# One full-size matmul beside each early maximum of the second cross-attention, in place of two beside the later ones

**Profiler page.** The page is one execution under the profiler, slowest core; times in us unless marked ns, Lnnn a source line. Parts: engine busy times, 40 slices in busy tenths (PEclk is TensorE's granted clock), DMA queues, the critical chain, the costliest instruction groups (busy, mean ns, idle before and its releaser), DMA issues.

```text
span 2788.1 us, 36792 instructions
## 1 busy us (share of the span) xinstructions
PE 2578.4 (92%) x13794; PEld 1534.7 (55%) x13798; DVE 1468.7 (53%) x3205; ACT 1128.5 (40%) x1614; POOL 1075.2 (39%) x727
## 2 busy tenths in 40 slices
PE   5786999999999999998899999958999999989997
PEld 3333555556566655664566666636443444468886
DVE  3444555555555555554533333347577887555545
ACT  3544344444444444443122221223187777731111
POOL 4667366765765666665000000052233232110001
PEclk8997899999999999998799999979899999989998
DMA  2001100000000000000899999720001000000000
GB/s 105 8 11 34 37 12 12 27 26 12 27 12 20 18 12 12 20 7 19 325 385 387 384 386 385 286 57 6 26 18 28 20 20 12 14 20 23 18 23 33
DMA packets 61346, 228.96 MB, mean 82 GB/s; under 512 B 17624, under 2 KB 31600, under 8 KB 45296
## 3 DMA queue, kind: packets, MB, share of 16 engines
q1 hardware_dynamic: 55280, 209.28, 20.5%
q0 software_dynamic: 3584, 9.84, 1.2%
q10 hardware_dynamic: 2304, 7.49, 0.7%
HBM read 214.37 MB, written 9.70 MB: 80 GB/s over the span
## 4 chain that ended last, share of the span: by engine, by line
PE 81%; DVE 7%; issue 3%; DMA 3%; ACT 3%; POOL 2%; SPq 0%; POOLq 0%; ACTq 0%; DVEq 0%
PE PS L686 8%; PE PS L1502 8%; PE PS L2101 7%; PE PS L669 6%; PE PS L717 5%; PE PS L1520 4%; PE PS L1116 4%; PE PS L1131 4%; PE PS L727 4%; PE PS L2089 4%; PE PS L701 3%; PE PS L1149 2%; PE PS L750 2%; DMA m_fb<-in_m_fb 2%; PE PS L673 2%
## 5 line engine op out<-in xcount | busy, mean ns | idle before, releaser
L950 POOL TENSOR_TENSOR x_A<-x_A,x_P 128x1024 f32<-128x1024 f32 x190 | 451.1, 2374 | 205.7 <-ACT x_P L797 191.7
L877 DVE CUSTOM_DVE_ANT_0 x_junk<-PS,x_mb 128x512 bf16<-128x512 f32 x512 | 331.0, 685 | 354.4 <-PE PS L701 354.1
L1256 DVE TENSOR_REDUCE y_Mx<-PS 128x1 f32<-128x512 f32 x512 | 326.3, 685 | 103.1 <-PE PS L1149 100.9
L797 ACT ACTIVATE x_P<-PS,x_kb 128x1024 f32<-128x1024 f32 x256 | 271.9, 1112 | 225.8 <-PE PS L673 223.7
L1206 ACT ACTIVATE y_P<-PS 128x1024 f32<-128x1024 f32 x256 | 257.4, 1025 | 94.6 <-PE PS L1131 92.5
L1502 PE MATMUL PS<-m_w,m_xt 128*128 128x512 f32 x624 | 283.2, 597 | 0.6 <-issue 0.6
L686 PE MATMUL PS<-x_P,x_V 128*64 128x512 f32 x1024 | 246.6, 602 | 0.0
L669 PE MATMUL PS<-x_Q,x_K 64*128 64x512 f32 x1536 | 230.8, 404 | 0.0
L2101 PE MATMUL PS<-n_xp,n_wp 128*128 128x512 f32 x816 | 211.7, 409 | 4.3 <-POOL n_wp L2217 4.3
L1723 POOL DMA_INDIRECT m_xb<-xd,m_idxi x39 | 37.0, 948 | 404.7 <-PE PS L1490 372.2
L1149 PE MATMUL PS<-y_K,y_Q 16*128 16x512 f32 x512 | 189.8, 498 | 1.6 <-ACT y_V L1220 0.3
(11 more groups left out here) (334 smaller groups left out, 4237.5 us busy)
## 6 DMA issues: line engine op xcount, KB each, us to landing
m_w<-in_m_w SPq DMA_DIRECT2D x39, 2048.0 KB, 11.6
m_fb<-in_m_fb SPq DMA_DIRECT2D x39, 1024.0 KB, 13.5
m_v<-in_m_w SPq DMA_DIRECT2D x39, 1024.0 KB
x_w<-in_x_w SPq DMA_DIRECT2D x32, 384.0 KB, 3.1
ys<-m_yb SPq DMA_DIRECT2D x39, 128.0 KB
n_wg<-in_n_w SPq DMA_DIRECT2D x17, 256.0 KB, 2.9
x_cT<-in_ctxT SPq DMA_DIRECT2D x4, 1024.0 KB, 6.2
y_c<-in_ctxT SPq DMA_DIRECT2D x6, 512.0 KB, 3.8
```

Source lines behind the costliest of these rows:

```text
L797: act.e.activation(Pt[gt % 6][:], PS[:, 2 * i:2 * i + 2, :], ACT.Exp, bias=kb[u // 8 % 2][:, kt:kt + 1], scale=scale).then_inc(s["exp"], 1)
L877: dve.e.tensor_tensor_reduce(junk[j % 2][:], ring.bank("max", v, j), mb[b % 2][:, half * 512:half * 512 + 512], 1.0, -3e38, ALU.add, ALU.m ...
L950: pool.e.tensor_tensor(A[u % 2][:], Pt[(gt - 1) % 6][:] if kt == 1 else A[u % 2][:], Pt[gt % 6][:], ALU.add).then_inc(s["add"], 1)
L1256: dve.e.tensor_reduce(Mx[v % 2][:, h, qt, half:half + 1], ring.bank("max", v, j), AX.X, ALU.max).then_inc(s["red"], 1)
```

**Old kernel.**

| | before |
|---|---|
| median of three runs | 2795.07 us |
| the profiled execution's own time | 2789.89 us |
| its span | 2788.1 us |
| TensorE busy (matmul) | 2578.4 us, 92% |
| VectorE busy | 1468.7 us, 53% |
| ScalarE busy | 1128.5 us, 40% |
| GpSimd busy | 1075.2 us, 39% |
| share of L1149 (the maxima's matmul) in the chain that ended last | 2% |
| L1149, matmuls of the maxima | 512 of them, 189.8 us busy, mean 498 ns |
| L1256, reductions of the maxima | 512 of them, 326.3 us busy, mean 685 ns |
| L1153, the two further matmuls of unit -1 | 64 of them, 388 to 796 ns, median 498 ns |

**Computes.**

```python
v = values.reshape(N, Lv, HEADS, HEAD_DIM)
k = keys.reshape(N, Lk, HEADS, HEAD_DIM)
q = query.reshape(N, Lq, HEADS, HEAD_DIM)
v = jnp.einsum('nlhd,ed->nlhe', v, Wv)
k = jnp.einsum('nlhd,ed->nlhe', k, Wk)
q = jnp.einsum('nlhd,ed->nlhe', q, Wq)
energy = jnp.einsum('nqhd,nkhd->nhqk', q, k)
attention = jax.nn.softmax(energy / jnp.sqrt(jnp.float32(EMBED)), axis=-1)
out = jnp.einsum('nhql,nlhd->nqhd', attention, v).reshape(N, Lq, EMBED)
return out @ Wo.T + bo
```

**Change tried.** The further matmul stands behind every maximum of a window with a negative number: one each for the 12 of unit -2 and the 32 of unit -1, 44 in all, in place of two each for the 32 of unit -1, 64 in all. It keeps its size, a 128 x 128 weight against 512 columns, always takes the first 128 columns of the same tile as its weight, and goes through the four score banks in turn.

```diff
@@ -1148,9 +1148,8 @@
                             pe.wait_ge(s["hi"], 3 * (v + 1))
                             pe.e.matmul(bank, Q[v % NBK][0][r, qt * P:(qt + 1) * P], K[v % NBK][0][r, half * 512:(half + 1) * 512],
                                         start=True, stop=True).then_inc(s["max"], 1)
-                            if u == -1:
-                                for i in range(2):
-                                    pe.e.matmul(one_bank[2 * (j % 2) + i], Q[0][0][:, i * P:(i + 1) * P], Q[0][0][:], start=True, stop=True)
+                            if u < 0:
+                                pe.e.matmul(one_bank[j % 4], Q[0][0][:, 0:P], Q[0][0][:], start=True, stop=True)
```

**Outcome.** The edit cost 0.82% of the run time.

The changed kernel took 2818.26 us, the median of ten runs (2811.25 to 2833.14), against 2796.67 us for the kernel before in the same comparison (ten runs, 2791.59 to 2834.38). The ratio is 1.0082, with a 95% interval of 1.0061 to 1.0103. So it is slower by 0.8%, 22 us by the medians, which is clear of noise and within 2%. The forecast was 2784 us and its range ended at 2799.

The account below looks back on a forecast made before the run. TensorE, slower than VectorE, was taken to bound the stretch. With the clock held, +2.8, -8.2, -5.5 and about 1.5 us returned by projections gave -12; weighed with -6 to -11 us, this gave 2784 us, range 2773 to 2799.

Parts of the forecast that it names:

- What bounds the stretch: Maxima before head pair 0 of the second cross-attention: TensorE, still slower than VectorE with one filler, sets the sum.
- The slots' lengths: Same maxima: a slot with one filler takes 0.85 us at full clock, about 1.41 at half.
- its saving of 8.2 us: Later slots: the 8 that ran at half clock fall from 1.87 to 0.85 us, -8.2 us.
- Whether the clock holds or returns: Maxima before the first scores: one filler per slot holds the clock, -12 us, or it still falls for 16 us, -6.
- sum of -12 us: All 44 slots, clock held: +2.8 early, -8.2 and -5.5 late, about 1.5 us returned by projections.
- its second case: Same stretch: the clock still falls for those 16 us, and the fillers saved leave about -6 us.
- The attention itself is unchanged.: After the maxima, from the first scores on: no change in the attention's time.
- The rival: One filler cannot raise a fallen clock: 38 slots at 1.41 us, +10; first windows, +10; about 2815 us; no separate chance.
- The early part: First 12 slots, bare before: with one filler each they grow from 0.62 to 0.85 us, +2.8 us.
- the prediction's first case: Maxima before the first scores: one filler per slot holds the clock, -12 us.

**Why the prediction was wrong.**

The main cause of the slower time is that with one further matmul per maximum, TensorE's clock does not come back from 1.2 to 2.4 GHz. In the profiled execution of the changed kernel it stood at 0.50 from about 1971 to 2063 us; before, it fell near 1973 us and was back by 1990. Changing only the later slots (a slot is one maximum with the further matmuls behind it) from two to one took 2817.93 us against 2795.12 (ratio 1.0108, 1.0050 to 1.0166), as large a loss in the total as that of the full change; in the profiled executions it brings 20.5 of the 27.5 us that the full change adds from the first maximum to the end of unit 0, the first unit of the attention. With two behind every maximum, the same matmul issued twice, the clock never fell in this stretch and the kernel took 2791.78 us against 2800.47. So it is once or twice that makes the difference. What it is in the second matmul that brings the clock back, the count, the size or the longer slot, no run separates.

- **What bounds the stretch.** The prediction said that TensorE sets the pace of every slot with a further matmul. That was right: from 1980 to 2060 us TensorE was busy 20.00 of every 20 us and VectorE 7.24 to 9.52, and over the whole launch VectorE waited 134.7 us for the maxima, in place of 100.9.
- **The slots' lengths.** It took 0.85 us at full clock and about 1.41 at half for a slot with one further matmul. Measured were 0.85 and 1.45 us, so the lengths were right. Their number was not: the prediction counted eight slots of the kernel before at half clock, where its trace has six and a seventh across the return, so even with a clock that holds, its saving of 8.2 us there would have been 6.6 (six times 1.02 and once 0.45).
- **Whether the clock holds or returns: the step that failed.** The prediction's sum of -12 us stood on "if one filler per slot holds the clock" (a filler is a further matmul), and its second case, -6 us, still let the clock come back after 16 us. It weighed only these two. Neither came. The clock fell about 5 us after the first maximum and did not return in the 60 us up to the first scores. The matmul that was taken out of each later slot was the one that brought the clock back in the kernel before.
- **"The attention itself is unchanged."** It was not: its first unit began at half clock and took 42.6 us in place of 29.9.
- **The rival.** The strongest way to the other side was named rightly, a filler too few to raise a fallen clock, with 10 us in the slots and 10 in the first windows, 2815 us. The trace shows 14.8 and 12.7 us, and 2818.26 us was measured, so its total came nearer than its two parts. Its weight was wrong: it lay outside the range, though nothing in the trace of the kernel before showed one further matmul per slot at either clock.
- **The early part.** The 12 early slots were forecast to cost 2.8 us more. One further matmul in them alone, with two later, cost 7 us in the trace (58.3 against 51.2 us to the first scores), since the clock fell there too and about half of them ran at 1.45 us.

The Trainium skill, "TensorE: Matmul & The Clock Gate", section "What's actually happening", says of the gate that "the default state is throttled, and activity releases the throttle". The direction agrees with the traces here, where two further matmuls released the clock and one did not. But the busy time of the profile did not tell the one from the other: TensorE was busy 20.00 of 20 us in each of the windows from 1980 to 2060 us, at a granted clock of 0.50.

The same page, section "HAM oscillation — how this bites in real kernels", gives as its abstract rule that TensorE should have no long idle gaps. Taken as enough by itself, that rule would have the changed kernel keep its clock, since TensorE had no gap there after the first maximum, and the time would have fallen as in the prediction's first case. The measurement decides: a stream without gaps lost its clock and did not get it back until 31 us into the attention.

What stays open: the totals differ by 22 us in the medians and by 35.0 us in the spans of the profiled executions, of which the one before (2789.89 us) lies 7 us under its median and the one after (2824.88 us) 7 us over. The stretch up to the end of unit 0 accounts for 27.5 us of the 35.0. A longer fall of the clock before the last maximum of the attention goes with 6.8 of a further 10.1. Such long falls there were in the profiled executions of the three kernels with one further matmul late and in none of the other five, but that is one execution of each, and how often they come was not measured. So part of the loss in the totals may lie outside the stretch that was changed.

**What to carry to other kernels.**

A matmul that computes nothing and does not change the granted clock only costs time: here a slot with it took 1.45 us at half clock, and one without it 0.61. And one that does change the clock need not pay: with two behind every maximum the clock held, and the kernel took 2800.34 or 2791.78 us. So look at the clock of the stretch with exactly the number of fillers that is planned; neither "less work" nor a busy TensorE says anything about it. Run the kernel without any filler as well. Here it was the fastest, 2779.16 us (0.9960 of the kernel before, 0.9931 to 0.9990), because the bare maxima are bound by VectorE at either clock, and the half clock cost only 4.4 us in the unit that followed.

**What the runs showed of the hardware that was not expected.**

- TensorE can be busy without a gap for 80 us and stay at 1.2 GHz: 20.00 us busy in each of four windows of 20 us, granted clock 0.50.
- The time to fall is not fixed. With no or one further matmul in the first slots the clock fell about 5 us after the first maximum (five kernels); after 12 slots with two it stood for another 15 us of slots with one, and then fell.
- The time to return in the same work, the first unit of the attention, was 10 us with no further matmul, 16 with two early and one late, and 31 with one late and one or none early (one profiled execution each). Why they differ is not shown.
- Ten bare maxima took 6.07 us at half clock and eleven took 6.75 us at full clock, about 0.61 us each, although the profile gives 685 ns for one reduction: consecutive reductions overlap by some 0.07 us, so the pace is read from start to start.
